# Strassen's seven products in feature layout for a gated scan and an integer-weight feed-forward on eight cores

## The chip, the cores and the metric
The kernel runs on all 8 cores of one Trainium2 chip, four cores on each of two dies. Each core has TensorE (PE, the matrix engine), VectorE (DVE), ScalarE (ACT), GpSimd (POOL) and SyncE (SP), and 16 DMA engines. The metric is the device time of the slowest core in microseconds, lower is better.

## The reference
The input x has 4 sequences of 2048 tokens and 2048 features. A layer is, in short:
```python
xn  = rmsnorm(x) * rms_w
og  = silu(xn @ Wga.T) * (xn @ Wgb.T)
f   = sigmoid(xn @ Wf.T + bf)
z   = (xn @ Wz.T) * sigmoid(xn @ Wzg.T)
h_t = f_t * h_(t-1) + z_t                 # bf16, along the tokens of a sequence
x   = layernorm(x + ((og * h) @ Wo.T + bo + x))
g, u = x @ dq(gate).T, x @ dq(up).T       # dq(w) = (w - 128) * scale of the row; 8192 rows
x   = layernorm(x + (silu(g) * u) @ dq(down).T)
```
The projections Wf, Wzg, Wz, Wga, Wgb and Wo are 2048 x 2048 in f32; gate and up are 8192 x 2048 and down 2048 x 8192, integers from 0 to 255.

## The kernel before
Two cores share a sequence, 1024 tokens each. The scan needs what the first half leaves to the second: each core recomputes f and z for the last 256 tokens of the first half (the prefix) and starts its own scan from the state these leave (the first core of a pair sets it to zero).

The work on TensorE is a list of groups. A group multiplies one 128-row block of weights (a tile of `wb`, 16 blocks of 128 x 128 in bf16) with the features of 512 tokens (256 in the prefix): 16 matmuls that add up in one of four PSUM banks, `psA[:, g % 4]`. The stages are: the prefix (16 x 3 groups of 256 tokens; the tokens' own normalization runs between them), f/zg/z for the 1024 tokens, ga/gb, the output projection, the layer norm, and then for each half of 512 tokens the 128 gate and up groups and the 16 down groups of 64 matmuls. The gate and up weights and the down weights are so read twice.

- `group` (L328) holds the matmuls of all stages but the down products, which are at L417. A group waits until the bank was emptied four groups ago and until its weights have landed.
- GpSimd issues the weight loads in the order of the groups (L259): 512 KB of bf16 each, cast on the way from f32 or from bytes, into four slots of `wb`; it waits until the slot's group is done.
- VectorE takes 128 from each tile of feed-forward weights in place (`take_off`, L725), multiplies up with the gated half (L736), z with its gate (L606, L632), gb with its gate (L648, then L651 with the scan's result) and does the scans (L617, L638).
- ScalarE empties the f, zg, ga and gate groups through sigmoid and silu (L457, L466, L472, L480, L514), the output and down groups into `evst` (L486, L522) and does the squares of the norms (L439, L495, L530).
- The residual is kept with tokens on the partitions in `ytm`. TensorE transposes the output and down results there in f32 (L378) and the normalized tokens back (L340, L398).
- SyncE loads the constants, on which all engines wait first, and stores the output (L245), 1 MB a time.

The lines of a group, and of the weights' offset:
```python
for k in range(16):
    ins = t.matmul(psA[:, g % 4, 0:n], wb[w % 4][:, k, :], src[:, k, sl],
                   start=(k == 0), stop=(k == 15))
ins.then_inc(s_mm, 1)
...
v.wait_ge(s_wb[w % 4], 16 * (w // 4 + 1))
v.tensor_scalar(wb[w % 4][:], wb[w % 4][:], -128.0, None, ALU.add).then_inc(s_off, 1)
```

Of the kernel before, what the change touches and what calls it, by code (L numbers as in the profile page):

```python
# [48 lines left out]

def w_gu(tc, ic, s):  # L50
    return W_FFN + tc * FFN_BLOCKS + ic * 2 + s


def w_dn(tc, hc, g4):
    return W_FFN + tc * FFN_BLOCKS + 2 * KI + hc * 4 + g4


def evacuated_by_vector(g):
    if g < G_FZ:
        return g % 3 == 2  # L60
    if g < G_GATE:
        return ((g - G_FZ) % 6) // 2 == 2
    if g < G_OUT:
        return (g - G_GATE) % 2 == 1
    if g < G_FFN:
        return False
    r = (g - G_FFN) % FFN_GROUPS
    return r < 2 * KI and r % 2 == 1

ACT_OUT, DVE_OUT = [], []
for _g in range(N_GROUPS):
    _v = int(evacuated_by_vector(_g))
    ACT_OUT.append((ACT_OUT[-1] if _g else 0) + 1 - _v)
    DVE_OUT.append((DVE_OUT[-1] if _g else 0) + _v)


def mm_count(g, part=3):

    n = g + 1
    for tc in range(2):
        n += 3 * min(KD, max(0, g - g_dn(tc, 0)))
        if g_dn(tc, 0) <= g <= g_dn(tc, KD - 1):
            n += part
    return n


def block_done(w):

    if w < W_FZ:
        return mm_count(w)
    if w < W_GATE:
        return mm_count(G_FZ + 2 * (w - W_FZ) + 1)
    if w < W_OUT:
        ks, s = divmod(w - W_GATE, 2)
        return mm_count(g_gate(ks, 1, s))
    if w < W_FFN:
        return mm_count(G_OUT + 2 * (w - W_OUT) + 1)
    tc, r = divmod(w - W_FFN, FFN_BLOCKS)  # L100
    if r < 2 * KI:
        return mm_count(g_gu(tc, 0, 0) + r)
    hc, g4 = divmod(r - 2 * KI, 4)
    return mm_count(g_dn(tc, hc), g4)


def build_program():
    nc = bass.Bass("TRN2", target_bir_lowering=False)
    es = contextlib.ExitStack()

    d_x = nc.dram_tensor("x_own", [NT, D], F32, kind="ExternalInput").ap()
    d_xp = nc.dram_tensor("x_pre", [PRE, D], F32, kind="ExternalInput").ap()
    d_mask = nc.dram_tensor("maskv", [128, 1], F32, kind="ExternalInput").ap()
    d_rmsb = nc.dram_tensor("rms_bcast", [128, D], BF16, kind="ExternalInput").ap()
    d_idb = nc.dram_tensor("ident_bf", [128, 128], BF16, kind="ExternalInput").ap()
    d_idf = nc.dram_tensor("ident_f32", [128, 128], F32, kind="ExternalInput").ap()
# [24 lines left out]
    xlnfm = sb("xlnfm", [128, KD, NT], BF16)
# [743 lines left out]
```

## Time and profile before
| | |
|---|---|
| time, median of 3 runs | 2344.2 us (2342.8 to 2688.53) |
| profiled execution, its own time | 2341.58 us |
| its span, slowest core | 2340.0 us (the eight: 2322.0 to 2340.0) |
| mean granted clock of TensorE by core | 0.975 to 0.979 of full |
| matmuls | 10528 |

The rows come from one profiled execution, of the slowest core (core 4, a first half). The engines are PE, DVE, ACT, POOL and SP; PEld is the weight load, which overlaps PE. A number behind a line is the line in the kernel's file. The granted clock is a share of full speed: 1.2 and 2.4 GHz are its two levels, so a value between is a mean over a stretch. Matmuls are pipelined: the mean duration of one contains its way through the array, and the distance from start to start is what a matmul costs.

### The profile page before, as it was taken

To read this page: it belongs to the slowest core of one execution; us is meant where nothing else is said; L and a number is where in the kernel's file an instruction comes from. 1 tells how busy PE (TensorE), PEld (TensorE's weight loads), DVE (VectorE), ACT (ScalarE), POOL (GpSimd) and SP (SyncE) were. 2 spreads that over 40 slices of the span, in tenths; PEclk is the share of its full clock that TensorE was granted. 3 is DMA by queue.
4 is the path that set the end of the run, shared out by engine and by line. 5 is a ranking of instruction groups with operands and counts; after the bars stand their busy time and mean duration, and the time that the engine had idled before them with its cause. 6 is when DMAs were issued, how large, how long until landed. Compare 5 with 4: busy or idle time off the path is not lost.

```text
span 2340.0 us, 27210 instructions; the slowest of 8 cores (2322.0 to 2340.0 us)
## 1 busy us (share of the span) xinstructions
PE 2155.2 (92%) x10528; PEld 1035.0 (44%) x10528; DVE 621.2 (27%) x1413; ACT 301.8 (13%) x564; POOL 338.6 (14%) x550
## 2 busy tenths in 40 slices
PE   2667999999999895999999999999999999999993
PEld 2444444444444453444444444444444444444441
DVE  2431000002333223333332322222233333323322
ACT  2521111111000114010101000000101010111001
POOL 1111000000001000121211112121112111111120
PEclk9899999999999997899999999999999999999997
DMA  5998444444456641344444444443444444444642
GB/s 102 169 170 145 75 77 77 75 78 73 74 82 98 108 73 36 108 152 153 150 156 146 153 147 151 151 146 131 148 153 153 153 153 153 153 144 154 215 144 100
DMA packets 81205, 297.21 MB, mean 127 GB/s; under 512 B 9904, under 2 KB 10032, under 8 KB 80048
## 3 DMA queue, kind: packets, MB, share of 16 engines
q0 software_dynamic: 78624, 286.30, 47.5%
q1 hardware_dynamic: 2448, 9.10, 1.0%
q8 instruction: 88, 1.44, 0.2%
q14 instruction: 45, 0.37, 0.1%
HBM read 271.25 MB, written 8.39 MB: 120 GB/s over the span
## 4 chain that ended last, share of the span: by engine, by line
PE 86%; DMA 9%; ACT 2%; issue 2%; DVE 2%; SPq 0%; POOL 0%; DVEq 0%; POOLq 0%; ACTq 0%
PE psA L328 65%; PE psA L417 19%; DMA wb<-wz 2%; DMA wb<-wf 2%; DMA ytm<-x_own 1%; PE psT L378 1%; DMA wb<-wzg 1%; ACT fbuf L495 1%; DMA maskv_sb<-maskv 1%; DMA wb<-wo 1%; DMA out<-xstage 1%; DMA wb<-wgu 0%; ACT xn_fm L530 0%; DMA wb<-wdn 0%; DVE wb L725 0%
## 5 line engine op out<-in xcount | busy, mean ns | idle before, releaser
L328 PE MATMUL psA<-xn_fm,wb 128*128 128x512 bf16 (+1 forms) x4864 | 992.3, 367 | 67.2 <-DMA wb<-wf 32.0
L328 PEld LDWEIGHTS psA<-xn_fm,wb 128*128 128x128 bf16 x4864 | 479.9, 99 | 578.2 <-issue 84.4
L328 PE MATMUL psA<-xlnfm,wb 128*128 128x512 bf16 x2560 | 554.4, 380 | 2.7 <-DVE xlnfm L590 2.7
L725 DVE TENSOR_SCALAR wb<-wb 128x2048 bf16<-128x2048 bf16 x384 | 267.7, 699 | 636.7 <-DMA wb<-wgu 317.9
L328 PEld LDWEIGHTS psA<-xlnfm,wb 128*128 128x128 bf16 x2560 | 250.8, 98 | 305.9 <-issue 5.2
L259 POOL DMA_DIRECT2D wb<-wgu x256 | 166.0, 648 | 789.9 <-PE psA L328 761.7
L417 PE MATMUL psA<-fbuf,wb 128*128 128x512 bf16 x1024 | 226.2, 379 | 3.4 <-DVE wb L725 3.4
L417 PE MATMUL psA<-zbuf,wb 128*128 128x512 bf16 x1024 | 226.2, 379 | 0.0
L514 ACT ACTIVATE gasil<-psA,gscv 128x512 bf16<-128x512 f32 x128 | 88.0, 687 | 794.8 <-PE psA L328 794.8
L417 PEld LDWEIGHTS psA<-zbuf,wb 128*128 128x128 bf16 x1024 | 100.2, 98 | 120.8
L417 PEld LDWEIGHTS psA<-fbuf,wb 128*128 128x128 bf16 x1024 | 100.0, 98 | 118.4 <-issue 4.3
L259 POOL DMA_DIRECT2D wb<-wdn x128 | 86.6, 677 | 372.1 <-PE psA L417 347.8
L328 PE MATMUL psA<-fbuf,wb 128*128 128x512 bf16 x512 | 116.8, 382 | 9.8 <-DMA wb<-wo 9.8
L632 DVE TENSOR_TENSOR zbuf<-psA,zgsig 128x512 bf16<-128x512 f32 x32 | 22.1, 691 | 312.5 <-PE psA L328 312.5
L661 DVE SCALAR_TENSOR_TENSOR ytm<-psT,ytm 128x128 bf16<-128x128 f32 x256 | 59.0, 285 | 119.8 <-PE psT L378 119.5
L736 DVE SCALAR_TENSOR_TENSOR fbuf<-psA,uscv,gasil 128x512 bf16<-128x512 f32 x64 | 48.0, 750 | 157.0 <-PE psA L328 157.0
L736 DVE SCALAR_TENSOR_TENSOR zbuf<-psA,uscv,gasil 128x512 bf16<-128x512 f32 x64 | 48.0, 750 | 148.0 <-PE psA L328 148.0
L328 PEld LDWEIGHTS psA<-fbuf,wb 128*128 128x128 bf16 x512 | 50.3, 98 | 64.6 <-issue 11.9
L522 ACT ACTIVATE evst<-psA,dscv 128x512 f32<-128x512 f32 x32 | 22.0, 687 | 428.0 <-PE psA L417 428.0
L648 DVE TENSOR_TENSOR zgsig<-psA,gasil 128x512 bf16<-128x512 f32 x32 | 22.1, 692 | 143.3 <-PE psA L328 143.3
L466 ACT ACTIVATE fbuf<-psA,fbv 128x512 bf16<-128x512 f32 x32 | 22.0, 687 | 201.2 <-PE psA L328 201.2
L480 ACT ACTIVATE gasil<-psA 128x512 bf16<-128x512 f32 x32 | 19.1, 597 | 194.4 <-PE psA L328 194.4
(77 smaller groups left out, 562.8 us busy)
## 6 DMA issues: line engine op xcount, KB each, us to landing
wb<-wgu POOLq DMA_DIRECT2D x256, 512.0 KB, 3.5
wb<-wdn POOLq DMA_DIRECT2D x128, 512.0 KB, 3.6
wb<-wf POOLq DMA_DIRECT2D x32, 512.0 KB, 8.4
wb<-wzg POOLq DMA_DIRECT2D x32, 512.0 KB, 8.0
wb<-wz POOLq DMA_DIRECT2D x32, 512.0 KB, 8.0
ytm<-x_own POOLq DMA_DIRECT2D x16, 512.0 KB, 13.9
wb<-wga POOLq DMA_DIRECT2D x16, 512.0 KB, 5.1
wb<-wgb POOLq DMA_DIRECT2D x16, 512.0 KB, 5.5
```

The costliest lines, as they stand in the source:

```text
L259: g.dma_start(out=wb[w % 4][:], in_=src).then_inc(s_wb[w % 4], 16)
L328: ins = t.matmul(psA[:, g % 4, 0:n], wb[w % 4][:, k, :], src[:, k, sl], start=(k == 0), stop=(k == 15))
L378: ins = t.transpose(psT[n % 2][:, j, :], evst[n % 2][:, j * 128:(j + 1) * 128], idf[:])
L417: ins = t.matmul(psA[:, g % 4, :], wb[w % 4][:, k, :], hview(g4 * 16 + k), start=(g4 == 0 and k == 0), stop=(g4 == 3 and k == 15))
L466: a.activation(fbuf[:, ks, tc * 512:(tc + 1) * 512], psA[:, g % 4, :], AF.Sigmoid, bias=fbv[:, ks:ks + 1]).then_inc(s_ao, 1)
L495: a.activation(scratch(j, c), src[:, j, c * 512:(c + 1) * 512], AF.Square, accum_out=statp[:, 4 * j + c:4 * j + c + 1]).then_inc(s_sq, 1)
L514: a.activation(gasil[ic % 3][:], psA[:, g % 4, :], AF.Silu, scale=gscv[:, ic:ic + 1]).then_inc(s_ao, 1)
L632: v.tensor_mul(zbuf[:, ks, tc * 512:(tc + 1) * 512], psA[:, g % 4, :], zgsig[tc][:]).then_inc(s_vo, 1)
L648: v.tensor_mul(zgsig[0][:], psA[:, g % 4, :], gasil[n % 3][:]).then_inc(s_vo, 1)
L661: ins = v.scalar_tensor_tensor(ytm[tc][:, j, dc * 128:(dc + 1) * 128], psT[n % 2][:, j, :], 1.0, ytm[tc][:, j, dc * 128:(dc + 1) * 128], A ...
L725: v.tensor_scalar(wb[w % 4][:], wb[w % 4][:], -128.0, None, ALU.add).then_inc(s_off, 1)
L736: v.scalar_tensor_tensor(hview(ic), psA[:, g % 4, :], uscv[:, ic:ic + 1], gasil[ic % 3][:], ALU.mult, ALU.mult).then_inc(s_vo, 1)
```

## The change
The program is written anew.

**Strassen.** Weights and tokens are each cut in half both ways: W in four blocks by output and input halves, x by input halves and token halves (H tokens). The four products of blocks are made from seven products of sums. A unit is one 128-row block of each output half, for all the core's tokens, so 7 products of 8 blocks of the contraction. Three pairs of PSUM banks (x, y, z) are turned on with each unit: M5 is made in x and M2 in y; ScalarE copies both to SBUF (t5, t2); M3 adds up on x and M4 on y, which gives two of the four results; M1 is made in z, and VectorE takes t5 + t2 from it; M6 adds up on x and M7 on y, and with VectorE's difference added they are the other two (ev). The next unit's x is z, its y is x and its z is y.
```diff
+M5, M2, M3, M4, M1, M6, M7 = range(7)
+SUM_OF = {M5: 0, M2: 1, M1: 2, M6: 3, M7: 4}
+RAW_OF = {M3: 0, M4: 3}
...
+    def slots(self, u):
+        return (-u) % 3, (1 - u) % 3, (2 - u) % 3
...
+                for k in range(8):
+                    if wait is not None:
+                        t.wait_ge(wait, base + 7 * k + pos + 1)
+                    lhs = wsum[u % 2][:, SUM_OF[pos], k, :] if pos in SUM_OF else raw[R.raw_slot(u)][:, RAW_OF[pos], k, :]
+                    for b in range(nb):
+                        ins = t.matmul(ps[:, 2 * slot + b, 0:w], lhs, op[:, k, b * w:(b + 1) * w],
+                                       start=(pos in (M5, M2, M1) and k == 0),
+                                       stop=(k == 7), skip_group_check=(pos in (M3, M4, M6, M7)))
+                ins.then_inc(s_mm, 1)
...
+                if u >= 1:
+                    t.wait_ge(s_d, 2 * u)
+                t.wait_ge(s_ws, 5 * u + 1)
+                product(u, M5)
+                t.wait_ge(s_ws, 5 * u + 2)
+                if u >= 1:
+                    t.wait_ge(s_e, 2 * u - 1)
+                product(u, M2)
+                t.wait_ge(s_t, 2 * u + 1)
+                product(u, M3)
+                t.wait_ge(s_t, 2 * u + 2)
+                product(u, M4)
...
+                if u >= 1:
+                    t.wait_ge(s_e, 2 * u)
+                product(u, M1)
+                t.wait_ge(s_ws, 5 * u + 4)
+                t.wait_ge(s_c, 2 * u + 1)
+                product(u, M6)
+                t.wait_ge(s_ws, 5 * u + 5)
+                t.wait_ge(s_c, 2 * u + 2)
+                product(u, M7)
```
VectorE makes the five sums of weight blocks of the next unit at the head of each unit, and, where a result becomes the input of a later product, the five sums of its quarters:
```diff
+                A = raw[slot]
+                W = wsum[u % 2]
+                for i, one, two, op in ((0, 0, 1, ALU.add), (1, 2, 3, ALU.add), (2, 0, 3, ALU.add),
+                                        (3, 2, 0, ALU.subtract), (4, 1, 3, ALU.subtract)):
+                    if i in which:
+                        v.tensor_tensor(W[:, i], A[:, one], A[:, two], op).then_inc(s_ws, 1)
...
+                v.tensor_tensor(dst[:, M3, k, :], q12, q22, ALU.subtract).then_inc(s_xo, 1)
+                v.tensor_tensor(dst[:, M4, k, :], q21, q11, ALU.subtract).then_inc(s_xo, 1)
+                v.tensor_tensor(dst[:, M1, k, :], q11, q22, ALU.add).then_inc(s_xo, 1)
+                v.tensor_tensor(dst[:, M6, k, :], q11, q12, ALU.add).then_inc(s_xo, 1)
+                v.tensor_tensor(dst[:, M7, k, :], q21, q22, ALU.add).then_inc(s_xo, 1)
...
+                if u + 1 < R.N and u + 1 != R.u_ffn:
+                    weight_sums(u + 1, range(5))
+                v.wait_ge(s_t, 2 * u + 2)
+                v.tensor_tensor(tu, tu, t2[:, u % 2, 0:H], ALU.add).then_inc(s_d, 1)
...
+                v.wait_ge(s_mm, 7 * u + 5)
+                v.wait_ge(s_d, 2 * u + 1)
+                v.tensor_tensor(cut(u, tu), psv(u, z), cut(u, tu), ALU.subtract).then_inc(s_d, 1)
```

**Tokens and carry.** The first core of a pair does 1120 tokens (H = 560, each product's columns in two pieces of 280), the second 928 (H = 464, one piece). Their parity in the core number is the role: even cores are first. The second core computes f, zg and z of all 1120 tokens of the first (24 units more, of 2 x 280 columns) and so has the exact state of the scan; it normalizes those tokens first and its own between units 2 and 21. Units per group of eight: f, zg, z, ga, gb for each p, then 8 of the output (o); then four times 16 of gate and up (g, u) and 8 of down (d).

**Layout.** Features stay on the partitions throughout, and x and out are handed over transposed, so the transposes are gone. The means over features are sums by matmuls with a [128, 32] matrix of ones into a 32-partition strip of PSUM for each quarter of the tokens (`stat_group`), spread again by an f32 matmul with a selecting matrix (`select`). At the norm between the halves and at the end:
```diff
+            g.wait_ge(s_bc, bc_counts(R)[2])
+            for k in range(8):
+                for j in range(2):
+                    if k >= 1:
+                        g.wait_ge(s_bt, bt_base(R)[1] + 2 * k)
+                        g.wait_ge(s_xo, xo_base(R)[1] + 7 * (k - 1) + 2)
+                    g.tensor_tensor(tt[j][:, 0:R.T], R.yln[:, k + 8 * j, :], mb[:, 0:R.T],
+                                    ALU.subtract).then_inc(s_subp, 1)
...
+                        v.tensor_tensor(R.fo[:, M5, k, :], tt[1][:, H:2 * H], rb[:, H:2 * H], ALU.mult).then_inc(s_xo, 1)
+                        v.tensor_tensor(R.fo[:, M2, k, :], tt[0][:, 0:H], rb[:, 0:H], ALU.mult).then_inc(s_xo, 1)
+                        v.tensor_tensor(tmp[:, 0, 0:H], tt[0][:, H:2 * H], rb[:, H:2 * H], ALU.mult).then_inc(s_bt, 1)
+                        v.tensor_tensor(tmp[:, 1, 0:H], tt[1][:, 0:H], rb[:, 0:H], ALU.mult).then_inc(s_bt, 1)
+                        combine(R.fo, k, H, tmp, xo0 + 7 * k, bt0 + 2 * k)
...
+                if k % 8 in (1, 3, 4, 6, 7):
+                    n_pool += 1
+                    v.wait_ge(s_subp, 16 + n_pool)
...
+                v.tensor_tensor(to, to, rb[:, 0:R.T], ALU.mult).then_inc(s_nrm, 1)
```

**Feed-forward weights** are loaded once, as bytes, by SyncE (512 KB each into two slots); ScalarE turns them into bf16 and takes 128 off in one instruction of 4096 elements a partition, two units ahead (`convert`). The other weights are cast by GpSimd's loads as before, 1 MB of bf16 each into three slots.

**Down sums.** The hidden 8192 features are done in four chunks. The down results of a chunk are added to f32 sums in DRAM (`d_y`): GpSimd stores a unit's four quarters, loads the sums of the unit after next, and adds two quarters' sums to the unit's difference; VectorE adds the other two.
```diff
+                    def store_y(jj):
+                        uu = R.u_down[jj // 8] + jj % 8
+                        g.wait_ge(s_c, 2 * uu + 2)
+                        g.wait_ge(s_e, 2 * uu + 2)
+                        g.dma_start(out=d_y[jj % 8][:, :, 0:R.H], in_=yb[jj % 2][:, :, 0:R.H]).then_inc(s_ys[jj % 2], 16)
...
+                        g.wait_ge(s_d, 2 * u + 2)
+                        g.wait_ge(s_yl[slot], 16 * ((j - 8) // 2 + 1))
+                        g.wait_ge(s_e, 2 * u)
+                        g.tensor_tensor(ev[:, 0, 0:R.H], t5[:, u % 2, 0:R.H], yb[slot][:, 3, 0:R.H], ALU.add).then_inc(s_dp, 1)
+                        g.tensor_tensor(ev[:, 1, 0:R.H], t5[:, u % 2, 0:R.H], yb[slot][:, 0, 0:R.H], ALU.add).then_inc(s_dp, 1)
```

## Rows read from the trace of the kernel before
**Rows 1.** The page: busy us (share) of each engine; granted clock in 40 slices.
```profile
PE 2155.2 (92%) x10528; PEld 1035.0 (44%) x10528; DVE 621.2 (27%) x1413; ACT 301.8 (13%) x564; POOL 338.6 (14%) x550
...
PEclk9899999999999997899999999999999999999997
```
**Rows 2.** Windows: start:end length, busy us of each engine (instructions), clock, DMA share, GB/s.
```profile
60.00:120.00 60.00, 37.00 (x288) 28.76 (x288) 29.15 (x72) 30.92 (x65) 9.68 (x19) 0.86 1.04 170
...
300.00:600.00 300.00, 300.00 (x1392) 136.02 (x1391) 33.55 (x42) 36.68 (x57) 22.32 (x44) 1.00 0.46 76
...
900.00:940.00 40.00, 14.34 (x110) 10.77 (x108) 20.12 (x76) 22.88 (x69) 0.53 (x1) 0.63 0.04 14
...
1700.00:2300.00 600.00, 597.52 (x2796) 274.45 (x2795) 175.62 (x356) 58.68 (x103) 110.76 (x168) 1.00 0.45 155
```
**Rows 3.** The chain that ended last, by engine.
```profile
PE 86%; DMA 9%; ACT 2%; issue 2%; DVE 2%; SPq 0%; POOL 0%; DVEq 0%; POOLq 0%; ACTq 0%
```
**Rows 4.** Timeline of POOL in gate/up: start, duration, line, wait before.
```profile
1087.94 0.53 POOL L259 DMA_DIRECT2D wb<-wgu  x1 [2.59 <-PE psA L328]
1091.39 0.53 POOL L259 DMA_DIRECT2D wb<-wgu  x1 [2.93 <-PE psA L328]
```
**Rows 5.** Timeline of PE at the end of the prefix stage.
```profile
208.80 1.91 PE L328 MATMUL psA<-xn_fm,wb 128*128 128x256 bf16 x16 [0.97 <-DMA wb<-wz]
210.54 1.06 PE L340 MATMUL psB<-idb,ytm 128*128 128x128 bf16 x16
```
**Rows 6.** Groups by form on DVE: shapes, count, busy us, mean ns of one, idle.
```profile
L736 DVE SCALAR_TENSOR_TENSOR fbuf<-psA,uscv,gasil 128x512 bf16<-128x512 f32 x64 | 48.0, 750 | 157.0 <-PE psA L328 157.0
...
L638 DVE TENSOR_TENSOR_SCAN hrot<-fbuf,carry,zbuf 128x1024 bf16<-128x1024 bf16 x16 | 37.5, 2344 | 0.1
L648 DVE TENSOR_TENSOR zgsig<-psA,gasil 128x512 bf16<-128x512 f32 x32 | 22.1, 692 | 143.3 <-PE psA L328 143.3
...
L651 DVE TENSOR_TENSOR fbuf<-zgsig,hrot 128x512 bf16<-128x512 bf16 x32 | 13.6, 425 | 6.2 <-DVE zgsig L648 6.2
...
L617 DVE TENSOR_TENSOR_SCAN hrot<-fbuf,zbuf 128x256 bf16<-128x256 bf16 x16 | 11.0, 686 | 1.4 <-DVE zbuf L606 1.4
...
L606 DVE TENSOR_TENSOR zbuf<-psA,zgsig 128x256 bf16<-128x256 f32 x16 | 6.8, 424 | 66.9 <-PE psA L328 66.8
```
**Rows 7.** Groups by form on ACT.
```profile
L514 ACT ACTIVATE gasil<-psA,gscv 128x512 bf16<-128x512 f32 x128 | 88.0, 687 | 794.8 <-PE psA L328 794.8
...
L495 ACT ACTIVATE fbuf<-ytm 128x512 bf16<-128x512 bf16 x32 | 19.6, 614 | 3.9 <-DVE ytm L661 2.1 <-DVE stat L701 1.8
...
L472 ACT ACTIVATE zgsig<-psA 128x512 bf16<-128x512 f32 x32 | 19.1, 597 | 90.8 <-PE psA L328 90.8
...
L457 ACT ACTIVATE zgsig<-psA 128x256 bf16<-128x256 f32 x16 | 6.1, 384 | 25.4 <-PE psA L328 25.1
```
**Rows 8.** Timeline of DVE in the prefix stage: a wait on its own result.
```profile
211.47 0.69 DVE L617 TENSOR_TENSOR_SCAN hrot<-fbuf,zbuf 128x256 bf16<-128x256 bf16 x1 [0.17 <-DVE zbuf L606]
```
**Rows 9.** DMA issues: queue, count, KB each, median us from issue to landing.
```profile
out<-xstage SPq DMA_DIRECT2D x8, 1024.0 KB, 4.2
```
**Rows 10.** Timeline of the start: ACT's first instruction.
```profile
24.48 1.28 ACT L439 ACT_TABLE_LOAD   x1 [24.48 <-DMA maskv_sb<-maskv]
```
**Rows 11.** Timeline of all engines in the down stage, first half.
```profile
1600.55 0.53 POOL L259 DMA_DIRECT2D wb<-wdn  x1 [2.45 <-PE psA L417]
...
1606.75 0.60 PE L378 MATMUL psT<-idf,evst 128*128 128x128 f32 x4
...
1607.18 7.07 PE L417 MATMUL psA<-fbuf,wb 128*128 128x512 bf16 x32
1607.45 0.90 POOL L259 DMA_DIRECT2D wb<-wdn  x1 [2.77 <-PE psA L417]
1607.54 0.69 DVE L725 TENSOR_SCALAR wb<-wb 128x2048 bf16<-128x2048 bf16 x1 [2.98 <-DMA wb<-wdn]
```

More of the change, by code:

```diff
@@ L72 @@
[L72 to L104, printed above, removed]
+T0, T1 = 1120, 928
@@ new lines, in build_program @@
+    o_raw = [take(8192) for _ in range(3)]
+    o_sum = [take(10240) for _ in range(2)]
+    o_t5, o_t2, o_e = take(8 * HMAX), take(8 * HMAX), take(8 * HMAX)
+    o_sg, o_bt = take(4 * TMAX), take(2 * TMAX)
+    o_f = take(4 * TMAX)
+    o_z = take(4 * TMAX)
+    o_hs = take(4 * TMAX)
+    o_og = take(4 * TMAX)
+    assert o_og == o_f + 12 * TMAX
+    raw = [at(o_raw[j], f"raw{j}", [128, 4, 8, 128], BF16) for j in range(3)]
+    wu8 = [at(o_raw[2] + 4096 * j, f"wu8_{j}", [128, 4, 8, 128], U8) for j in range(2)]
@@ new lines, in half, with operand, n_go, stat_counts @@
+    def half(view, h, H):
+        return view[:, h * H:(h + 1) * H]
+    STAT_OWN0, STAT_FIN, STAT_SEL, BUILD0 = 2, 11, 12, 14
+    def operand(R, u, pos):
+        kind = R.kinds[u][0]
+        if u < R.n_pre:
+            return R.xo_pre[:, pos]
+        if u < R.u_out:
+            return R.xo[:, pos]
+        if kind == "o":
+            return R.go[:, pos]
+        if kind == "d":
+            return R.ho[:, pos]
+        return R.fo[:, pos]
+    def n_go(p):
+        return 7 * (p + 1)
+    def stat_counts(R):
+        first = 8
+        own = first + (8 if R.second else 0)
+        ln1 = own + 8
+        return first, own, ln1, ln1 + 8
@@ L242, in sync_program, with load_u8 @@
                 sy.dma_start(out=dst[:], in_=src).then_inc(s_const, 16)
-            for tt in range(NTT):
-                sy.wait_ge(s_ln, tt + 1)
-                sy.dma_start(out=d_out[tt * 128:(tt + 1) * 128, :], in_=xstage[:]).then_inc(s_st, 16)
-            sy.wait_ge(s_st, 16 * NTT)
+            def load_u8(i):
+                u = R.u_ffn + i
+                kind, p, _ = R.kinds[u]
+                if i < 2:
+                    last = max(w for w in range(R.u_ffn) if w % 3 == 2)
+                    sy.wait_ge(s_mm, 7 * last + 7)
+                else:
+                    sy.wait_ge(s_cv, i - 1)
+                src = d_dn[p] if kind == "d" else d_gu[kind][p]
+                sy.dma_start(out=wu8[i % 2][:], in_=src).then_inc(s_u8[i % 2], 16)
@@ new lines, in sync_program @@
+            last_down = R.u_down[3] - R.u_ffn
+            for i in range(2, R.N - R.u_ffn):
+                load_u8(i)
+                q = i - last_down - 1
+                if 0 <= q < 8:
+                    if q == 0:
+                        sy.wait_ge(s_mm, 7 * R.u_down[3])
+                        sy.wait_ge(s_xls[0], 16 * 12)
+                        sy.wait_ge(s_xls[1], 16 * 12)
+                    if q >= 2:
+                        sy.wait_ge(s_yf, 4 * (q - 1))
+                    sy.dma_start(out=R.xres[q % 2][:, :, 0:R.H], in_=d_xl[q][:, :, 0:R.H]).then_inc(s_xll[q % 2], 16)
@@ L881 @@
     for core in range(8):
-        b, half = core // 2, core % 2
-        out[b, half * NT:(half + 1) * NT, :] = res.results[core]["out"]
+        b, second = core // 2, core % 2
+        got = res.results[core]["out"].reshape(D, TMAX)
+        if second:
+            out[b, T0:] = got[:, :T1].T
+        else:
+            out[b, :T0] = got.T
     return out
```

1503 lines of the change are left out of this document (849 added, 654 removed).

## The prediction
> **What bounds the kernel now.** I read the busy line and the slice line of the granted clock first [rows 1]: PE is busy 92% of the span, the other engines 13 to 27%, and the clock is full nearly everywhere. The windows say where PE is not full [rows 2]: in the first stage (37 of 60 us busy, granted 0.86, while the DMA share is 1.04) and round the layer norm (14.3 of 40 us); from 240 us on, the stages are solid: 300 of 300 us, 597.5 of 600. The chain gives PE 86% and DMA 9% [rows 3]. So TensorE's columns are the time, plus three idle stretches: the start, the norm, the tail. The change has to be weighed in those four places, and in a fifth: whether VectorE, ScalarE and GpSimd, nearly idle now, keep up with what is moved onto them.
>
> **Prices.** PE: a DMA issue follows each group of 16 matmuls of 512 columns, and two such issues stand 3.45 us apart [rows 4]: 215.7 ns a matmul, 2.4 over 512/2.4. At 256 columns, a group starts at 208.80 and the transposes behind it at 210.54 [rows 5]: 108.8 ns, 2.1 over. The 16 transposes of 128 columns take 1.06 us, 66 ns each with their weight load, so a load fits beside anything wider. I take columns/2.4 + 2.6 ns: 119.3 ns for 280 columns and 195.9 for 464. VectorE [rows 6]: two inputs, one in PSUM or f32: 692 ns at 512 and 424 at 256, hence 0.158 us + n/0.96; two bf16 inputs: 425 at 512, hence 0.158 + n/1.92; scalar_tensor_tensor 750 at 512, hence 0.217 + n/0.96; the scan 0.686 at 256 and 2.344 at 1024, hence 0.133 + 2.16 n. ScalarE [rows 7]: 384 ns at 256 and 597 at 512 from PSUM, hence 0.171 + 0.83 n, with a bias or scale 0.09 more; from SBUF 614 at 512. A hand-over between instructions costs 0.17 [rows 8]. GpSimd computes nothing now; no row prices it.
>
> **Part 1, the products.** The slower core of a pair (1120 tokens) runs 144 units of 7 x 8 x 2 matmuls of 280 columns: 16128 x 119.3 = 1924 us (now: 9216 x 215.7 + 768 x 109 = 2072, and the transposes, which go). The other core runs 24 units of that kind and 144 of 56 matmuls of 464: 321 + 1580 = 1900.
> Added on PE are the sums for the norms by a matrix of ones: 16 matmuls of 280 for each of 8 output units and 8 last down units, inside a product unit for 14 of these. No row shows matmuls into 32-partition strips: one after another they cost 1.9 us, 27 in all; if four strips run at once, a quarter, 7. I take 27, the nearest row being a plain matmul.
>
> **Part 2, does PE wait inside a unit?** One unit is 7 products of 1.91 us, 13.36 in all. The copy of M5 has to be there one product later: 0.17 + 0.64 against 1.91. VectorE needs per unit: five weight sums of 1024 bf16, 0.69 each, 3.46; four f32 combinations of 560, 0.74 each, 2.96. A gate unit stops there (6.4); an up unit adds four scalar_tensor_tensor (3.2) and five bf16 sums (2.25): 11.9. The pair 18.3 against 26.7 on PE. A z unit costs 14.5 (two scans of 1120, 2.55 each) and a gb unit 13.4, but the five of an attention group 47 against 67. Order matters more than load: after an up unit's last product VectorE is busy 4.3 us, then the next weight sums (7.8), then T5+T2 (8.5); M1 of the next unit ends at 9.5 and its subtraction is wanted by 13.4. That holds. After a z unit it is 7.1 + 3.5 + 0.7 = 11.3, the subtraction ends at 12.2: still ahead. On the 464 core a pair is 16.8 (18.3 with the hand-overs) against 21.9, and an up unit frees VectorE for the subtraction 0.1 us before M1 ends, 3 before it is wanted. ScalarE's byte conversion, 4096 elements, is 3.7 us if bytes read like the rows, from 8.6 to 12.2 in the unit; it delays nothing up to 5 us, and at twice the price the next M5 copy is 0.9 us late in each of 32 gate units, 30 us. I take nothing.
> Where the cover is thin: the 464 core builds its own normalized tokens after units 14 to 21, 5 us of VectorE each, and loads of weights queue behind those of the tokens on GpSimd. That delays the subtraction by some 5 us where the unit ended in scans, 2 elsewhere: 20 to 30 us.
>
> **Part 3, the down sums.** Per unit 1.15 MB goes out and 1.15 MB comes back. 1 MB landed 4.2 us after its issue [rows 9]. GpSimd waits for the store's landing before it issues the load, with its two additions for the present unit queued behind; store from 1.5, load issued by 7, the additions due after M1's subtraction at 10.4, the loaded sums needed at 19. At twice the landing time the load is late by 3 and PE by nothing that matters. Bytes instead of a casting load cost no PE time either way. Nothing.
>
> **Part 4, the start.** Constants hold every engine until 24.5 us [rows 10]; this stays. Then a chain per eighth of the tokens: two squares of 1120 on ScalarE (1.12 each) and four narrow matmuls at the low clock (0.93), each round waiting for the other: 3.6 x 8 = 29, to 55. Root and reciprocal, with a table load of 1.28, 5.3; four f32 selecting matmuls (by the four f32 transposes of 128 columns that took 0.43, 0.84 ns a column, doubled for the clock: 0.47 each [rows 11]) and copies: 62.5. Then VectorE builds the seven operands, 8 x (4 x 0.80 + 5 x 0.45 + 0.3) = 46; M5 lacks only its last eighth at 103.5, from where PE runs dense.
>
> **Part 5, the norm between the halves.** From the last output product: residual and two squares and 16 cold matmuls, 6.5; statistics with a table load 7; eight selections and copies 4.5: 18. Then GpSimd subtracts the mean from two tiles of 1120, VectorE scales four halves (2.96) and sums five (2.25), eight times. For one GpSimd subtraction the bounds are VectorE's f32 price, 1.33, and the scan's, 2.55, the slowest of the rows; I take 2.55. A round is then 3.2 + 5.2 = 8.4: 18 + 5.1 + 7 x 8.4 + 6.2 = 88, and 2 for the clock, which is granted at 0.63 in this stretch today. Bounds: 69 to 90.
> The Trainium skill speaks against this arrangement: "GPSIMD Engine Reference", section 1 (Specifications), has GpSimd share its SBUF interfaces with VectorE and contend with two-input VectorE instructions. The trace has a sign of it: a DMA issue on GpSimd takes 0.53 us alone and 0.90 where a VectorE instruction runs beside it [rows 11].
>
> **Part 6, the tail.** Four results, squares and statistics 15.8; selection 4.5; then VectorE does 6 subtractions and 16 multiplications of 1120, 22 x 1.33 + 1 = 30.3, with GpSimd's ten beside them (25.5); the last store 3.2: 54.
>
> **The sum** for the 1120 core: 103.5 + 1924 - 1.7 (M5 already run) + 2 (low clock) + 27 + 90 + 54 = 2198. For the other: 103.5 + 1900 + 2 + 28 + 79 + 47 + 25 = 2185. The slower sets the time. The profiled execution took 2341.6 for a span of 2340.0, and the median is 2344.2, so 4 is added: **2202 us**, 6% less than now. Two per cent, 2297 to 2391, is about what a measurement of this kernel tells from no change.
>
> **Rivals.**
> (a) GpSimd and VectorE take turns where I let them overlap. A norm round becomes 2.96 + 2.25 + 5.1 + 0.2 = 10.5, and the tail serial: 15 + 25 more, 2242. For it: the 0.90 row. Against: that row is an issue beside a one-input instruction.
> (b) The cheap ends: strips at once, GpSimd at 1.33. 2202 - 20 - 23 = 2159.
> (c) The weight sums run at one element a cycle, 1.22 each. On the 464 core a pair costs VectorE 23.6 against 21.9, an attention group 59 against 55, and the early units lose some 35 more: 54 + 33 + 35 = 122 on 2185, so 2311, within 2%. Against it: two bf16 inputs did 512 in 425 ns [rows 6]; for it: those were flat tiles, these are slices.
> (d) Slower: VectorE becomes the bound of the 464 core. It decides from 21.9 us of VectorE a gate/up pair; if all its bf16 sums run at one element a cycle, the pair takes 24.8, an attention group 61, the start 12 more and the norm 9: 93 + 50 + 40 + 21 = 204 on 2185, 2393.
> (e) Slower: the granted clock doesn't stay full. Short waits in the first stage leave it at 0.86 [rows 2]; over the 1951 us of PE that would be 318 more, 2520. Against: 1.00 over 300 us windows with all eight cores dense. The Trainium skill has another reason for it: "TensorE: Matmul & The Clock Gate", part 1, tells of a limiter that holds a die at 13/16 of the clock once three of its cores run dense matmuls. The trace disagrees: 1.00 with four of each die dense, and a change that makes PE no denser gives no reason why that should turn.
>
> **Chances.** Forecast 0.62 (own range 2160 to 2250), (a) 0.15, (b) 0.03, (c) 0.09, (d) 0.06, (e) 0.05. The range takes in (a) to (c) with the bounds: 2145 to 2320. Faster by over 2%: 0.80; within: 0.09; slower: 0.11.
>
> **What would show it.** Right: 280-column matmuls starting 119 ns apart with no wait of PE longer than a hand-over in gate/up; first solid PE slice near 104 us; one PE gap of 88 us at the norm with GpSimd as releaser; 54 us behind the last product; the even cores a little longer than the odd. Wrong: idle PE before M5 or M2 of a unit released by VectorE (c, d), PE waiting for T5 copies (conversion), for loaded sums in the down units, a granted clock under 0.95 in the solid stretches, or GpSimd instructions above 2.6 us.

## The result, and the profile after

The changed kernel takes 2223.6 us (median of four runs, 2218.91 to 2225.98) against 2344.33 for the kernel before, measured beside it (median of four, 2342.8 to 2688.53): a ratio of 0.9485, interval 0.9465 to 0.9504. The forecast was 2202. Executions in which the cores of one die run long at a lower granted clock (in one of the kernel before, of 2732.12 us, a die stood at 0.814 to 0.825) are left out of the ratio, as is the one of 2688.53.

The profiled execution took 2223.88 us. The spans of the cores lie between 2209.9 and 2222.3 us; the slowest is core 7, a second core of its pair, and core 0, a first core, has 2213.7. In each of the four executions the slowest was a second core (7, 3, 3 and 1). The page of core 7, which answers to [rows 1] and [rows 3]: busy time of each engine, the granted clock in 40 slices, and the chain by engine.

```profile
PE 1956.0 (88%) x11184; PEld 1076.0 (48%) x11184; DVE 1495.8 (67%) x2396; ACT 844.4 (38%) x856; POOL 212.2 (10%) x230
...
PEclk9889999999999999997599999999999999999995
...
PE 84%; DVE 9%; issue 3%; DMA 2%; ACT 1%; SPq 0%; POOL 0%; DVEq 0%; ACTq 0%; POOLq 0%
```

Against core 4 before, PE lost 199 us of busy time and VectorE gained 875: the columns are bought with sums. In the chain DMA fell from 9% [rows 3] to 2, and VectorE rose from 2 to 9. The clock's slices dip at the same three places as before, the start, the norm and the tail.

The windows answer to [rows 2]: start:end, length, busy us of PE, PEld, DVE, ACT, POOL, clock, DMA share, GB/s. First core 0 (gate/up, and nearly the whole feed-forward part):

```profile
1200.00:1500.00 300.00, 300.00 (x2520) 246.33 (x2518) 181.39 (x283) 133.79 (x97) 30.50 (x32) 1.00 0.28 99
1100.00:2130.00 1030.00, 1030.00 (x8717) 843.49 (x8716) 629.96 (x979) 465.77 (x350) 87.56 (x92) 1.00 0.27 95
```

and core 7 in gate/up:

```profile
1200.00:1500.00 300.00, 300.00 (x1534) 149.89 (x1533) 195.21 (x336) 162.13 (x137) 7.31 (x10) 1.00 0.25 82
```

300.00/2520 is 119.05 ns for 280 columns, 300.00/1534 is 195.6 for 464: the forecast had 119.3 and 195.9. PE is solid for 1030 us, its clock at the upper level. What PE did wait for on core 0 is the view of its waits (us in total, times, longest):

```profile
PE ps L515 <- DVE wsum L768: 72.8, 1, 72.8
...
PE ps L515 <- DVE og L879: 4.1, 1, 4.1
```

Every line but the last, those left out too, belongs to the start, the norm or the tail. The 72.8 is the wait for the norm's rounds; it is put down to the weight sums because VectorE makes those right behind the last round (from 844.89, PE starts at 845.83). The last line is a wait between two products that I had not seen coming. It falls in the last unit ahead of the output units (its operand is still xo_a), before M6:

```profile
636.04 4.17 PE L515 MATMUL ps<-xo_a,wsum 128*128 128x280 bf16 x22 [4.07 <-DVE og L879]
```

At the head of this unit VectorE makes the weight sums of the next, the first output unit, and waits 8.2 us for that unit's weights, until 631.49. GpSimd had issued them at 617.47, behind a load of the residual which itself waits for the scans.

Against the steps of the forecast, both in us (the end of a stage is read in PE's timeline):

| core 0 (first of its pair) | forecast | measured |
|---|---|---|
| M5's last eighth | 103.5 | 100.6 |
| products, with the sums for the norms | 1951 | 1940.8 |
| gap at the norm (the 2 for the clock in it) | 90 | 92.9 |
| tail | 54 | 79.4 |
| span | 2198 | 2213.7 |

| core 7 (second) | forecast | measured |
|---|---|---|
| M5's last eighth | 103.5 | 122.1 |
| products, sums, own tokens | 1955 | 1957.7 |
| gap at the norm | 79 | 78.5 |
| tail | 47 | 64 |
| span | 2185 | 2222.3 |

So three sizes were off: the tail on both, the sums for the norms on core 0, and the constants on core 7.

**The tail.** VectorE and GpSimd on core 0 behind the last selection (start, duration, line, form, idle before and its releaser):

```profile
2156.62 1.32 DVE L1062 TENSOR_TENSOR to_a<-yfin_a,mb 128x1120 f32<-128x1120 bf16 x1 [7.12 <-ACT rb L629]
2158.05 6.61 DVE L1065 TENSOR_TENSOR to_a<-to_a,rb 128x1120 f32<-128x1120 f32 x2
2164.57 3.44 DVE L1062 TENSOR_TENSOR to_a<-yfin_a,mb 128x1120 f32<-128x1120 bf16 x1
...
2191.44 1.31 DVE L1062 TENSOR_TENSOR to_a<-yfin_a,mb 128x1120 f32<-128x1120 bf16 x1
```

```profile
2156.66 33.68 POOL L467 TENSOR_TENSOR to_a<-yfin_a,mb 128x1120 f32<-128x1120 bf16 x10 [22.16 <-ACT rb L629]
```

The same VectorE instruction takes 1.31 or 1.32 us at both ends of the tail and 3.3 to 3.4 in the middle, and the middle ends where GpSimd's ten end, at 2190.34. GpSimd's own take 3.4 each there. The work from the first subtraction to the last multiplication is 49.1 us, where 30.3 were forecast.

**The norm.** One round on core 0, first GpSimd, then VectorE:

```profile
781.25 5.01 POOL L416 TENSOR_TENSOR tt<-yln_a,mb 128x1120 f32<-128x1120 bf16 x2 [3.01 <-DVE bt L1034]
790.09 2.52 POOL L416 TENSOR_TENSOR tt<-yln_a,mb 128x1120 f32<-128x1120 bf16 x1 [3.84 <-DVE bt L1034]
```

```profile
781.51 2.56 DVE L814 TENSOR_TENSOR fo_a<-bt,fo_a 128x560 bf16<-128x560 bf16 x1
784.00 2.57 DVE L815 TENSOR_TENSOR fo_a<-fo_a 128x560 bf16<-128x560 bf16 x1
786.49 0.44 DVE L816 TENSOR_TENSOR fo_a<-fo_a,bt 128x560 bf16<-128x560 bf16 x1
```

Two of the five bf16 sums take 2.56 us instead of 0.45, each about as long as the GpSimd instruction that had begun before it (2.5); the first, at 781.14, had begun before GpSimd, and the last two run when GpSimd is done. The round is 8.85 us from one GpSimd pair to the next.

**The start.** The first instruction that needs the constants, on core 0 and on core 7 [rows 10]:

```profile
31.82 1.28 ACT L601 ACT_TABLE_LOAD   x1 [31.82 <-DMA off<-offset]
```

```profile
53.38 1.28 ACT L601 ACT_TABLE_LOAD   x1 [53.38 <-DMA off<-offset]
...
122.09 4.36 PE L515 MATMUL ps<-xo_pre,wsum 128*128 128x280 bf16 x18 [4.22 <-DVE xo_pre L822]
```

On the other second cores it starts at 42.26 to 46.28. GpSimd's first loads, on core 0 of the kernel before and of the changed one:

```profile
3.21 1.20 POOL L267 DMA_DIRECT2D ytm<-x_pre  x2 [2.50 <-issue]
```

```profile
3.44 4.41 POOL L367 DMA_DIRECT2D xs_a<-x_own  x8 [2.74 <-issue]
```

Before, two loads of tokens and three of weights, 512 KB each, ran beside the constants; now it is eight of tokens, 560 KB each, and three of weights, 1 MB each.

### The profile page after: what moved, and what is told of

It is laid out like the page before. It is cut to its first block, busy times and chain, and to the rows that moved or that the text cites. A ratio compares the mean times of both kernels' runs of the same rounds, so it can differ in the third digit from the quotient of the medians.

```text
span 2222.3 us, 32626 instructions; the slowest of 8 cores (2209.9 to 2222.3 us)
## 1 busy us (share of the span) xinstructions
PE 1956.0 (88%) x11184; PEld 1076.0 (48%) x11184; DVE 1495.8 (67%) x2396; ACT 844.4 (38%) x856; POOL 212.2 (10%) x230
## 4 chain that ended last, share of the span: by engine, by line
PE 84%; DVE 9%; issue 3%; DMA 2%; ACT 1%; SPq 0%; POOL 0%; DVEq 0%; ACTq 0%; POOLq 0%
PE ps L515 82%; DMA off<-offset 2%; DVE hscan L981 1%; DVE to_b L1065 1%; DVE wsum L768 1%; PE ps L473 1%; DVE fo_b L814 1%; DVE fo_b L815 1%; PE ps L478 1%; DMA raw<-wo 0%; ACT sq L601 0%; DVE to_b L1062 0%; SPq L312 0%; ACT sqo L730 0%; DVE bt L827 0%
## 5 line engine op out<-in xcount | busy, mean ns | idle before, releaser
L515 PE MATMUL ps<-fo_b,wsum 128*128 128x464 bf16 x2560 | 514.9, 360 | 61.7 <-DVE wsum L768 61.7
L768 DVE TENSOR_TENSOR wsum<-raw 128x1024 bf16<-128x1024 bf16 x840 | 518.6, 682 | 63.4 <-DMA raw<-wf 53.9
L615 ACT ACTIVATE raw<-wu,off 128x4096 bf16<-128x4096 uint8 x96 | 355.5, 3704 | 132.7 <-PE ps L515 124.5
L515 PEld LDWEIGHTS ps<-fo_b,wsum 128*128 128x128 bf16 x2560 | 251.1, 98 | 314.5 <-issue 64.9
L515 PE MATMUL ps<-xo_b,wsum 128*128 128x464 bf16 x1600 | 322.6, 361 | 5.3 <-DVE og L879 4.7
L706 ACT ACTIVATE t<-ps 128x464 f32<-128x464 f32 (+1 forms) x168 | 95.5, 568 | 515.7 <-PE ps L515 515.7
L515 PE MATMUL ps<-xo_pre,wsum 128*128 128x280 bf16 x1920 | 246.5, 290 | 44.4 <-DVE xo_pre L822 31.3
L515 PE MATMUL ps<-ho_b,wsum 128*128 128x464 bf16 x1280 | 256.8, 359 | 0.0
L515 PEld LDWEIGHTS ps<-xo_pre,wsum 128*128 128x128 bf16 x1920 | 190.0, 100 | 95.8 <-issue 49.9
L515 PE MATMUL ps<-fo_b,raw 128*128 128x464 bf16 x1024 | 211.0, 359 | 0.0
L708 ACT ACTIVATE t<-ps 128x464 f32<-128x464 f32 (+1 forms) x168 | 95.5, 569 | 168.3 <-PE ps L515 168.3
```

The lines of the kernel that those rows point to most:

```text
L515: ins = t.matmul(ps[:, 2 * slot + b, 0:w], lhs, op[:, k, b * w:(b + 1) * w], start=(pos in (M5, M2, M1) and k == 0), stop=(k == 7), skip_g ...
L615: a.activation(raw[i % 2][:].rearrange("p a b c -> p (a b c)"), wu8[i % 2][:].rearrange("p a b c -> p (a b c)"), AF.Identity, bias=off[:, ...
L706: a.activation(cut(u, t5[:, u % 2, 0:H]), psv(u, x), AF.Copy).then_inc(s_t, 1)
L708: a.activation(cut(u, t2[:, u % 2, 0:H]), psv(u, y), AF.Copy).then_inc(s_t, 1)
L768: v.tensor_tensor(W[:, i], A[:, one], A[:, two], op).then_inc(s_ws, 1)
```

## The experiments

The first three ask whether two-input instructions of GpSimd and VectorE exclude each other, and what that costs; the next three take the start, the down sums and VectorE's cover, and the last puts the cures together. Where the constants are not loaded first, they reached the second cores at 37.8 to 53.4 us, differently in each execution, and the total follows; so the effects are read mostly on core 0.

**VectorE does the whole tail.** GpSimd's loop at the end is taken out:

```diff
-            for k in range(KD):
-                if k % 8 in (1, 3, 4, 6, 7):
...
-                    g.tensor_tensor(R.to[k % 12][:, 0:R.T], R.yfin[:, k, :], mb[:, 0:R.T], ALU.subtract).then_inc(s_subp, 1)
...
-                if k % 8 in (1, 3, 4, 6, 7):
...
-                    v.wait_ge(s_subp, 16 + n_pool)
-                else:
...
-                    v.tensor_tensor(to, R.yfin[:, k, :], mb[:, 0:R.T], ALU.subtract).then_inc(s_sub, 1)
+                v.tensor_tensor(to, R.yfin[:, k, :], mb[:, 0:R.T], ALU.subtract).then_inc(s_sub, 1)
```

> At the end, VectorE does all 16 subtractions of the mean itself; GpSimd does none. Theory A (GpSimd and VectorE take turns on the SBUF where both read two tensors, which is why a VectorE subtraction or multiplication of 1120 takes 3.4 us in the tail beside GpSimd and 1.3 without): 32 instructions of 1.3 us, 42 us from the first subtraction to the last multiplication on an even core where it is 49 now; the total 5 to 8 us less. Theory B (the stores of the result that run at the same time make them long): the multiplications stay at 3.4 us and the stretch takes over 80 us.

Measured: 2211.25 us in total, core 0's span 2204.0. VectorE on core 0, its first instruction there and its last:

```profile
2154.90 1.32 DVE L1051 TENSOR_TENSOR to_a<-yfin_a,mb 128x1120 f32<-128x1120 bf16 x1 [7.12 <-ACT rb L622]
...
2196.32 1.32 DVE L1054 TENSOR_TENSOR to_a<-to_a,rb 128x1120 f32<-128x1120 f32 x1
```

With ten instructions more, VectorE needs 42.7 us instead of 49.1: each of the 32 takes 1.32. GpSimd's help cost more than it saved. That is the 42 of theory A; B falls. The total fell by 12 where 5 to 8 were expected, as on core 7 the constants also came 7 us earlier in this execution (46.07).

**GpSimd's ten subtractions beside it, for nobody.** To the kernel above are added ten subtractions on GpSimd whose results are not read, so no wait ties them to VectorE:

```diff
+            for n in range(10):
...
+                g.tensor_tensor(dummy[n % 4][:, 0:R.T], R.yfin[:, n, :], mb[:, 0:R.T], ALU.subtract).then_inc(s_dum, 1)
```

> As the run before, VectorE does all 32 instructions of the tail, but GpSimd also does ten subtractions of the same size beside them, into scratch that nobody reads. Theory A: some ten VectorE instructions take 3.4 us, the rest 1.3: 63 us, 20 more than without GpSimd. Theory B, or GpSimd and VectorE independent: the same as without GpSimd's, whatever that is.

Measured: 2229.33 in total, core 0's span 2224.4, 20.4 more than in the run above. Core 0, GpSimd and then VectorE:

```profile
2155.32 33.69 POOL L469 TENSOR_TENSOR dummy<-yfin_a,mb 128x1120 f32<-128x1120 bf16 x10 [21.82 <-ACT rb L631]
```

```profile
2159.89 3.43 DVE L1060 TENSOR_TENSOR to_a<-yfin_a,mb 128x1120 f32<-128x1120 bf16 x1
...
2190.30 1.33 DVE L1063 TENSOR_TENSOR to_a<-to_a,rb 128x1120 f32<-128x1120 f32 x1
...
2216.95 1.32 DVE L1063 TENSOR_TENSOR to_a<-to_a,rb 128x1120 f32<-128x1120 f32 x1
```

Same 32 instructions, same data, no wait between the engines: 63 us instead of 42.7. VectorE's are long exactly while GpSimd's run, and 1.32 again from 2190.30 on. That shows the cause: GpSimd's instructions beside VectorE's. And it is a wait for the other engine's whole instruction, not a slower pace: VectorE's last long one ends at 2190.2, 1.2 us, its own length, behind GpSimd's last at 2189.0; and at the norm a sum of 0.45 takes 2.56. One of each makes 3.4 us, against 1.32 plus the 2.3 of GpSimd alone (the first two subtractions of the norm on core 0, done in 4.59 before VectorE starts).

**VectorE does the norm's subtractions too** (the tail left as it was):

```diff
-            for k in range(8):
-                for j in range(2):
...
-                    g.tensor_tensor(tt[j][:, 0:R.T], R.yln[:, k + 8 * j, :], mb[:, 0:R.T], ALU.subtract).then_inc(s_subp, 1)
...
+                        for j in range(2):
+                            v.tensor_tensor(tt[j][:, 0:R.T], R.yln[:, k + 8 * j, :], mb[:, 0:R.T], ALU.subtract).then_inc(s_subp, 1)
```

> At the norm between the halves VectorE does the 16 subtractions of the mean too; GpSimd does none. Theory A: VectorE's first two sums of a round (2.56 us each, for 0.45) lose their wait for GpSimd; a round takes 2 x 1.25 + 4 x 0.65 + 5 x 0.37 + 0.3 = 7.3 where it is 8.85 now, and PE's gap goes from 93 to about 79 on an even core. Rival (the sums were long for another reason and GpSimd's part is hidden): a round is 8.85 + 2.5 = 11.4, the gap 113.

Measured: 2207.74 in total, core 0's span 2199.5. VectorE on core 0, the start of one round and of the next:

```profile
773.08 2.56 DVE L1026 TENSOR_TENSOR tt<-yln_a,mb 128x1120 f32<-128x1120 bf16 x2 [7.68 <-ACT rb L621]
...
780.36 2.56 DVE L1026 TENSOR_TENSOR tt<-yln_a,mb 128x1120 f32<-128x1120 bf16 x2
```

A round is 7.28 us instead of 8.85 and the gap 79.9 instead of 92.9, as theory A had it (7.3 and 79). Two subtractions cost VectorE 2.56; the wait for GpSimd's two had cost it twice 2.1 (2.56 for 0.45).

**Constants ahead of the tokens.** GpSimd waits for the constants, which SyncE loads, before it issues the tokens:

```diff
+            g.wait_ge(s_const, N_CONST)
             for k in range(8):
                 g.dma_start(out=R.xs[:, k], in_=src[k])
```

> GpSimd issues the loads of the tokens only when the constants have landed. Theory: the constants land late (32 us on an even core, 53 on core 7) since their packets stand behind the tokens' in the DMA engines; alone they land by 14 us, the tokens follow one eighth every 3.5 us, and M5's last eighth starts at about 88 instead of 101 (even) and 97 instead of 122 (core 7): 10 to 15 us less in total. Rival (the constants are slow in themselves): they land at the same time as now, the tokens later, and everything moves back by 10 us or more.

Measured: 2206.34 in total, 17 less where 10 to 15 were expected, and spans of 2201.9 to 2204.8, the cores now together. Core 0, then core 7:

```profile
9.06 4.41 POOL L368 DMA_DIRECT2D xs_a<-x_own  x8 [8.36 <-DMA off<-offset]
...
44.18 3.10 DVE L769 TENSOR_TENSOR wsum<-raw 128x1024 bf16<-128x1024 bf16 x5 [44.18 <-DMA raw<-wf]
...
91.95 4.36 PE L516 MATMUL ps<-xo_a,wsum 128*128 128x280 bf16 x18 [4.22 <-DVE xo_a L823]
```

```profile
104.51 4.04 PE L516 MATMUL ps<-xo_pre,wsum 128*128 128x280 bf16 x18 [4.22 <-DVE xo_pre L823]
```

GpSimd's wait of 8.36 us ends at 9.06: the last constant, issued at 6.36, landed 2.1 us later, at 8.5 instead of 31.8 (on core 7 at 16.3 instead of 53.3). So it was the tokens' and weights' loads that had delayed them; in what way the loads hold each other up, no run shows. Core 0 gained 8.6 and core 7 17.6 us, less than the 12.6 and 25 expected (88 and 97). The second line shows what is late next: the first weight sums stand ahead of the root on VectorE, and their weights, behind the tokens now, land at 44.18.

**A quarter of the down sums through DRAM.** Only one of each unit's four quarters is stored and loaded (the loads are cut in the same way), so this kernel leaves three quarters of the sums behind from chunk to chunk:

```diff
-                        g.dma_start(out=d_y[jj % 8][:, :, 0:R.H], in_=yb[jj % 2][:, :, 0:R.H]).then_inc(s_ys[jj % 2], 16)
+                        g.dma_start(out=d_y[jj % 8][:, 0:1, 0:R.H], in_=yb[jj % 2][:, 0:1, 0:R.H]).then_inc(s_ys[jj % 2], 16)
...
```

> The down sums: only one of the four quarters of a unit goes to DRAM and comes back, the waits stay (so three quarters of the sums are not carried between chunks). If the round trip is hidden, as predicted: no change, under 3 us, and no wait of PE in the down units in either. Rival (the landing of store and load holds GpSimd and with it VectorE and PE): the down units of chunks 2 to 4 get shorter, 0.3 us or more each, 8 us or more in all.

Measured: 2214.91 in total, core 0's span 2212.0. The feed-forward window of core 0, to be held against the same window above:

```profile
1100.00:2130.00 1030.00, 1030.00 (x8717) 843.51 (x8715) 630.28 (x979) 465.22 (x349) 87.63 (x93) 1.00 0.17 56
```

The traffic falls from 95 to 56 GB/s, PE's 1030.00 of 1030 stays, with as many matmuls. The trip through DRAM is hidden; the 2 us less in span are no more than two first cores differ by.

**Each weight sum twice.** The price of VectorE's largest new task is doubled, to see how near VectorE is to being the bound:

```diff
+                for i, one, two, op in sums:
+                    v.tensor_tensor(W[:, i], A[:, one], A[:, two], op).then_inc(s_dum, 1)
+                v.wait_ge(s_dum, 5 * u + 5)
+                for i, one, two, op in sums:
```

> Each of the five weight sums is made twice, 3.4 us of VectorE more in every unit. By the prediction's working VectorE becomes the bound of the odd cores: a gate/up pair then costs it 25 us against 21.9 on PE, an attention group 63 against 55, the units with the normalization of their own tokens 12 a unit more than they have: 99 + 64 + 35, so about 190 us more, 2410; the even cores, with 25.2 against 26.7, lose 2 us in the units after scans, some 20 us in all. Rival (the cover is wider than worked out, since VectorE's instructions follow each other more closely than their durations): under 100 us more.

Measured: 2387.58 in total; the first cores' spans 2251.8 to 2256.0 (about 41 more), the second cores' 2381.7 to 2386.0 (about 172 more). So the second cores do turn to VectorE as the bound, as the rival (d) had it; how each stage takes it differs from the working. PE of core 1 in gate/up, two pairs of units:

```profile
1313.52 6.43 PE L516 MATMUL ps<-fo_b,wsum 128*128 128x464 bf16 x32 [0.71 <-DVE bt L905]
...
1336.58 6.43 PE L516 MATMUL ps<-fo_b,wsum 128*128 128x464 bf16 x32 [0.71 <-DVE bt L905]
```

and of PE's waits on core 7 that of the down units:

```profile
PE ps L516 <- DVE yb L914: 33.9, 23, 3.1
```

A pair takes 23.06 us against 21.9, only 37 us in 32 pairs where 99 were expected. Most of the rest of the 81 us that the feed-forward part lost on core 1 stands in the down units, in the waits for L914. VectorE on core 1 in one of them shows why it has so little room there:

```profile
1693.50 0.64 DVE L914 TENSOR_TENSOR yb<-ps,yb 128x464 f32<-128x464 f32 x1
...
1696.77 0.64 DVE L927 TENSOR_TENSOR yb<-ps,ev 128x464 f32<-128x464 f32 x1 [1.54 <-POOL ev L458]
1697.97 0.64 DVE L930 TENSOR_TENSOR yb<-ps,ev 128x464 f32<-128x464 f32 x1 [0.56 <-POOL ev L459]
...
1705.29 0.64 DVE L914 TENSOR_TENSOR yb<-ps,yb 128x464 f32<-128x464 f32 x1
```

It waits 2.1 us a unit for GpSimd's two additions, and with twice 3.1 of sums the unit takes 11.79 (L914 to L914) where PE needs 10.95. The attention part of core 1 lost 52 (64 expected), the prefix 27 (35) and the output units 9. The first cores were expected to lose 20 and lost 41. PE's waits on core 0 have 35 of these: 11.2 for VectorE's difference from M1 (L920) in eight attention units, 4.7 round the output units, 3.2 more at the norm, and 15.5 for L914 in nine down units.

**All cures together.** VectorE does both norms, with the mean, and at the norm the inverse root, in bf16; the constants come first; the first weight sums stand behind the statistics; the first output weights ahead of the residual's load:

```diff
-    mb = at(o_f, "mb", [128, TMAX], F32)
+    mb = at(o_f, "mb", [128, TMAX], BF16)
...
+            load_w(R.u_out)
...
-            weight_sums(0, range(5))
...
+            weight_sums(0, range(5))
...
+                mid = tt[k % 2][:, 0:R.T]
+                v.tensor_tensor(mid, R.yfin[:, k, :], mb[:, 0:R.T], ALU.subtract).then_inc(s_sub, 1)
...
+                v.tensor_tensor(to, mid, rb[:, 0:R.T], ALU.mult).then_inc(s_nrm, 1)
```

> All that the runs pointed to: constants first, GpSimd out of the norm and the tail, and besides the mean in bf16 (so that a subtraction of 1120 takes two elements a cycle, 0.66 us instead of 1.25), the root's inverse in bf16 at the norm between the halves, the first weight sums behind the statistics instead of before them, and the first output weights loaded ahead of the residual. Worked out for an even core from the rows of the runs before: start 9 + 6 less, a norm round 2 x 0.66 + 4 x 0.37 + 5 x 0.36 + 0.2 = 4.8 where it was 8.85, 33 less, a tile of the tail 0.66 + 0.1 + 1.25 = 2.0, 32 in all where it was 49, 17 less, output weights 4 less: 2213 - 69 = 2144, and the odd cores about the same. Total about 2150, 0.917 of the kernel before. Rival (the odd cores' own losses, the own-token statistics and operands, now set the time): 2165.

Measured in five rounds: 2156.92 us, ratio to the kernel before 0.9215, interval 0.92 to 0.9229. That beats both kernels. Core 0's product with the last eighth, its first gate product and two steps of its tail:

```profile
84.54 4.14 PE L503 MATMUL ps<-xo_a,wsum 128*128 128x280 bf16 x18 [4.22 <-DVE xo_a L811]
...
790.38 6.17 PE L503 MATMUL ps<-fo_a,wsum 128*128 128x280 bf16 x32 [41.04 <-DVE wsum L757]
...
2101.22 0.74 DVE L1056 TENSOR_TENSOR tt<-yfin_a,mb 128x1120 bf16<-128x1120 bf16 x1 [6.89 <-ACT rb L617]
...
2103.31 0.73 DVE L1056 TENSOR_TENSOR tt<-yfin_a,mb 128x1120 bf16<-128x1120 bf16 x1
```

A step of the tail is 2.09 us. Core 0 came down by 72.5 us where 69 were expected. The first cores have 2140.0 to 2143.9, but the second cores, at 2150.8 to 2155.1, now set the time, which lies between the two expectations. PE's waits inside the solid part are theirs, on core 1:

```profile
PE ps L461 <- ACT sqo L719: 9.9, 8, 1.2
PE ps L503 <- DVE t L904: 9.0, 4, 2.8
```

## Why the prediction was right and where it was wrong

**Products: right.** 119.05 and 195.6 ns against 119.3 and 195.9, and no wait of PE in gate/up [rows 4, 5].

**PE never waits inside a unit: right for the feed-forward part.** The five weight sums take 682 ns each (691 forecast) and the conversion of bytes 3.704 us (3.7). Groups by form on core 7, with count, busy us and mean ns of one:

```profile
L768 DVE TENSOR_TENSOR wsum<-raw 128x1024 bf16<-128x1024 bf16 x840 | 518.6, 682 | 63.4 <-DMA raw<-wf 53.9
L615 ACT ACTIVATE raw<-wu,off 128x4096 bf16<-128x4096 uint8 x96 | 355.5, 3704 | 132.7 <-PE ps L515 124.5
```

That excludes rivals (c) and (d), whose sums took 1.22 us. Doubling the sums produced the bound of (d), but in gate/up it cost 37 us of the 99 worked out, and more than thirty in the down units, where VectorE also waits for GpSimd. Rival (e) did not occur: the clock was granted at 1.00 in windows of 300 us. The limiter of which "TensorE: Matmul & The Clock Gate" in the Trainium skill, part 1, tells does not show in those windows either: 1.00 on each of the eight cores from 1200 to 1500, all dense.

**The second cores' own tokens: right in the sum, by other parts, which is luck.** Products with sums and own tokens took 1957.7 against 1955. But the cost is not only VectorE's building. PE of core 7 from one unit to the next while the statistics run:

```profile
163.15 0.28 PE L473 MATMUL ps<-sqo,ones 128*32 128x232 bf16 x4
164.66 0.28 PE L473 MATMUL ps<-sqo,ones 128*32 128x232 bf16 x4 [1.23 <-ACT sqo L730]
...
178.34 0.28 PE L473 MATMUL ps<-sqo,ones 128*32 128x232 bf16 x4
```

A unit takes 15.19 us (163.15 to 178.34) instead of 13.33 (112 matmuls of 119.05 ns): PE, whose order is fixed, waits 1.23 for ScalarE's second square, and the rest goes to the narrow matmuls. Eight times 1.86 is 15 us; the end of the statistics took 6 (a wait of 4.8 for VectorE, 1.6 of selections); building took 17 more, read from three units in 44.4 us against 40.1. The forecast had 25 for building and 28 for the sums.

**Sums for the norms: mis-sized, 27 for 8.** I took four 32-column strips as if they ran one after another, for want of a row. PE of core 0 in the last output unit, with the sums of the one before:

```profile
746.56 0.30 PE L473 MATMUL ps<-yln_a,ones 128*32 128x280 bf16 x4
746.69 0.29 PE L473 MATMUL ps<-sq,ones 128*32 128x280 bf16 x4
...
747.15 5.89 PE L515 MATMUL ps<-go_a,wsum 128*128 128x280 bf16 x48
```

Four matmuls start 0.12 to 0.13 us after the four before them, and 16 take 0.59: the four strips run at once. That is the lower end I had given, and 19 us less; the unforeseen 4.1 ahead of the first output unit went against it.

**Down sums hidden: right**, shown by the quarter and by PE's waits, of which none lies in the down units.

**Start: its sum near on core 0, its terms wrong, and 18.6 short on core 7.** That the constants go on holding every engine until 24.5 us was the failed step: three times as much is loaded beside them now, and they landed at 31.8 and 53.4. On core 0 rounds of 2.84 us instead of 3.6 (the narrow matmuls at once again) and of 4.85 instead of 5.75 in the building covered for it. On core 7 they could not. Constants first brought core 7 to 104.5, next to the 103.5 forecast.

**Norm: 88 and 2 forecast, 92.9.** A round was 8.85 instead of 8.4. The taking of turns of rival (a) does happen, yet a round costs less than its 10.5: three of the five sums still lie beside GpSimd's pair (5.01), two of them caught, and VectorE's instructions start 0.65 and 0.36 us apart where 0.74 and 0.45 had been added up. On core 7 the gap was 78.5 of 79.

**Tail: the step that failed, 54 for 79.4.** That GpSimd's ten run beside VectorE's 22 is what did not hold, and the sign named for it came: GpSimd's took 3.4 us, over 2.6. Of the 25 more, 18.8 lie in the subtractions and multiplications (49.1 for 30.3), 4.8 in the end of the stores (8.0 for 3.2; why, is open) and 2 ahead of them. Rival (a) gave the tail 25 more. Its mechanism is shown by the two experiments on the tail; its size is met only with the stores, as the mechanism alone is 18.8. I had put its chance at 0.15, because the one row for it, GpSimd's 0.90 for 0.53 beside VectorE [rows 11], was a DMA issue. The cited rule of the Trainium skill was the right warning, and another page of it, "SBUF — State Buffer", section "Who interferes with whom", is sharper: a VectorE instruction with two SBUF inputs contends with a GpSimd instruction that reads SBUF, and the shared port pair is an exclusive lock. The trace agrees: 2.56 for a sum of 0.45 behind a GpSimd instruction of 2.5, and 3.43 for 1.32. By the same rule an instruction with only one input in SBUF goes free, and so it is in the down units of core 0, GpSimd ahead of VectorE, which takes its usual 0.74 in the middle of GpSimd's addition:

```profile
1714.51 1.40 POOL L458 TENSOR_TENSOR ev<-t,yb 128x560 f32<-128x560 f32 x1
```

```profile
1714.65 0.74 DVE L922 TENSOR_TENSOR yb<-ps,ev 128x560 f32<-128x560 f32 x1 [1.74 <-POOL ev L457]
```

The forecast's 2202 and the measured 2223.6 differ so by the tail (+25), the norm (+3), the products (-10) and the start (-3) on the first cores, and by the constants (+19) and the tail (+17) on the second, which made core 7 the slowest. That 2202 came within 1% is in part luck: on the first cores misses of 28 us one way met 13 the other way.

## What to carry to other kernels

Work given to GpSimd beside VectorE is no help if both read two tensors of SBUF: price it as if one waited for the other, and leave it to VectorE where GpSimd's instruction is the longer one. Before you count on an early small load, look at which large loads other queues issue at that moment: here one of 0.5 KB took 24.6 us. Where an engine has room on average, go through the stages one by one: doubling one task shows which has none.

## What the runs showed of the hardware that was not expected

- GpSimd and VectorE, each with two SBUF inputs of 1120 columns, take 2.32 and 1.32 us alone and 3.4 together; a bf16 sum of 560 goes from 0.45 to 2.56.
- VectorE's reciprocal of 280 f32 took 1.90 us, an addition of that size 0.45; a reciprocal of 232 took 1.60.
- Sixteen matmuls of 280 columns into four 32-column strips took 0.59 us, 37 ns each.
- The last of the small constants that SyncE issues, at 2.86 to 7.14 us on core 0, landed at 31.8 when GpSimd's loads of tokens and weights ran from 3.44 on; it landed at 8.5 when those waited.
- The second cores, whose program is the other branch, start later: SyncE's first load at 6.71 us on core 7, at 2.86 on core 0. That the branch is the reason is not shown.
